# Where tiles start inside a 128-byte line: heads' tiles on the line, feed-forward weights 96 bytes past it, in a decoder layer

### What does this kernel compute?

```python
def reference(x, ctx_1024, ...):                       # x (4, 512, 512), ctx (4, 512, 256), all float32
    # 1. causal self-attention, 16 heads of 128, with rotary embedding
    h = layernorm(x)
    q, k = rope(heads(h @ Wq)), rope(heads(h @ Wk)); v = heads(h @ Wv)
    attn = softmax(where(causal, -1e30, q @ k.T / sqrt(128)))
    x = x + merge(attn @ v) @ Wo                        # Wo (2048, 512)
    # 2. attention weights made of the context alone, applied to the features of x
    query, key = ctx_1024 @ Wq2.T + bq, ctx_1024 @ Wk2.T + bk
    x = x + einsum('bln,bmn->blm', layernorm(x), softmax(query @ key.T))
    # 3. gated feed-forward, 4096 wide, weights in 4-bit codes with one scale for 32 values
    h = layernorm(x)
    gate, up = h @ dequant(Wg).T, h @ dequant(Wu).T
    return x + (gelu_tanh(gate) * up) @ dequant(Wd).T
```

### Which lines change?

`place` gets a parameter `past`. A tile of 1,024 bytes or more (per partition) now starts at the next address that is `past` bytes above a multiple of 128; smaller tiles go on as before. `past` is 0 for all but the feed-forward weights and gated tiles (`w_hi`, `w_lo`, `w_f`, `gated`, `g_hi`, `g_lo`), where it is 96.

Before, the stretch begins at a multiple of 128 (1,152 here), and everything up to `rope_t` has a size that is a multiple of 128. The small tiles behind it take 608 bytes, which is 4 x 128 + 96. All later tiles have sizes that are multiples of 128, so they all lay 96 bytes past one. So the tiles come to lie like this, as address modulo 128:

| tiles | before | after |
|---|---|---|
| x, x_others, xT, xn, xe, ident, mask, rope_t | 0 | 0 |
| swap, turned, qk, prob, pT, c, v, wqk_raw, wo_raw, wh, wv | 96 | 0 |
| value, packed, bits, scales_gu, scales_dn, cx, xw | 96 | 0 |
| w_hi, w_lo, w_f, gated, g_hi, g_lo | 96 | 96 |

No instruction, no wait and no order is changed.

```diff
+LINE, FFN_PAST = 128, 96
-        def place(name, shape, dt):
+        def place(name, shape, dt, past=0):
             size = int(np.prod(shape[1:])) * (1 if dt in (FP8, U8) else 4)
+            if size >= 1024:
+                cursor[0] = (cursor[0] - past + LINE - 1) // LINE * LINE + past
             t = nc.alloc_sbuf_tensor_at(name, shape, dt, offset=cursor[0])
...
         wqk_raw = place("wqk_raw", [P, 2, 2, KC * HD], F32)
+        cursor[0] += FFN_PAST
         raw_end = cursor[0]
...
-        w_hi[0], w_lo[0] = place("w0_hi", [P, 3, 2, D], F32R), place("w0_lo", [P, 3, 2, D], F32R)
-        w_f = place("w_f", [P, 3, 2, D], F32)
+        w_hi[0], w_lo[0] = place("w0_hi", [P, 3, 2, D], F32R, FFN_PAST), place("w0_lo", [P, 3, 2, D], F32R, FFN_PAST)
+        w_f = place("w_f", [P, 3, 2, D], F32, FFN_PAST)
...
-        w_hi[1], w_lo[1] = place("w1_hi", [P, 3, 2, D], F32R), place("w1_lo", [P, 3, 2, D], F32R)
+        w_hi[1], w_lo[1] = place("w1_hi", [P, 3, 2, D], F32R, FFN_PAST), place("w1_lo", [P, 3, 2, D], F32R, FFN_PAST)
...
-        gated = place("gated", [P, 2, 2 * Q], F32)
-        g_hi, g_lo = place("g_hi", [P, 2, 2 * Q], F32R), place("g_lo", [P, 2, 2 * Q], F32R)
+        gated = place("gated", [P, 2, 2 * Q], F32, FFN_PAST)
+        g_hi, g_lo = place("g_hi", [P, 2, 2 * Q], F32R, FFN_PAST), place("g_lo", [P, 2, 2 * Q], F32R, FFN_PAST)
```

### What does the profiler show before the change?

How to read it: one execution, slowest core, us unless ns; L and a number is a source line. 1 busy time by engine, 2 the same in 40 slices (tenths; PEclk the granted TensorE clock), 3 DMA queues, 4 the chain that set the end, 5 groups by cost and what they waited for, 6 DMA issues and landing times.

```text
span 355.8 us, 5990 instructions; the slowest of 8 cores (354.8 to 355.8 us)
## 1 busy us (share of the span) xinstructions
PE 348.5 (98%) x2142; PEld 306.6 (86%) x2142; DVE 312.6 (88%) x634; ACT 201.1 (57%) x351; POOL 83.0 (23%) x57
## 2 busy tenths in 40 slices
PE   8999999999999999999999999999999999999996
PEld 8778788888888888887777689989999999999995
DVE  5898989889898788887799797999999999999973
ACT  3347566765576655754776746544555554455530
POOL 0053455423553224430568300000000000000000
PEclk9999999999999999999999999999999999999999
DMA  6997634446424465114101000101010101100001
GB/s 173 303 245 151 201 98 123 71 132 135 117 68 135 112 166 143 55 37 113 47 5 61 1 2 0 59 31 31 29 32 29 32 29 46 40 34 1 2 0 59
DMA packets 13853, 28.04 MB, mean 79 GB/s; under 512 B 1664, under 2 KB 4480, under 8 KB 13824
## 3 DMA queue, kind: packets, MB, share of 16 engines
q1 hardware_dynamic: 13824, 27.66, 28.6%
HBM read 27.13 MB, written 0.52 MB: 78 GB/s over the span
## 4 chain that ended last, share of the span: by engine, by line
PE 87%; DVE 6%; DMA 3%; issue 2%; SPq 1%; ACT 1%; DVEq 0%
PE bank L449 22%; PE bank L450 22%; PE bank L451 22%; PE bank L536 3%; DMA wv_raw<-wv_in 3%; PE bank L583 2%; PE bank L711 2%; PE bank L564 2%; PE bank L565 2%; PE bank L567 2%; DVE w_f L1189 1%; PE bank L599 1%; PE bank L588 1%; PE bank L578 1%; PE bank L579 1%
## 5 line engine op out<-in xcount | busy, mean ns | idle before, releaser
L802 ACT ACTIVATE w_hi<-w_f 128x1024 fp32r<-128x1024 f32 x48 | 50.9, 1061 | 42.9 <-DVE w_f L1189 41.9
L450 PE MATMUL bank<-xT,w_hi 128*128 128x256 f32 x240 | 67.5, 281 | 0.0
L449 PE MATMUL bank<-xT,w_hi 128*128 128x256 f32 x240 | 67.5, 281 | 0.0
L451 PE MATMUL bank<-xT,w_lo 128*128 128x256 f32 x240 | 67.4, 281 | 0.0
L404 POOL TENSOR_TENSOR wh_lo<-wqk_raw,wh_hi 128x1024 fp32r<-128x1024 f32 x15 | 36.0, 2402 | 109.0 <-ACT wh_hi L802 90.8
L1198 DVE TENSOR_TENSOR w_lo<-w_f,w_hi 128x1024 fp32r<-128x1024 f32 x46 | 54.6, 1213 | 0.5 <-ACT w_hi L802 0.5
L449 PEld LDWEIGHTS bank<-xT,w_hi 128*128 128x128 f32 x240 | 45.3, 189 | 0.5
L450 PEld LDWEIGHTS bank<-xT,w_hi 128*128 128x128 f32 x240 | 45.2, 188 | 0.5
L451 PEld LDWEIGHTS bank<-xT,w_lo 128*128 128x128 f32 x240 | 45.4, 189 | 0.0
L449 PE MATMUL bank<-xT,wh_hi 128*128 128x256 f32 (+1 forms) x132 | 44.1, 334 | 0.5 <-DVE wh_lo L1072 0.3
L451 PE MATMUL bank<-xT,wh_lo 128*128 128x256 f32 (+1 forms) x132 | 44.2, 335 | 0.0
(11 more groups left out here) (153 smaller groups left out, 808.9 us busy)
## 6 DMA issues: line engine op xcount, KB each, us to landing
wqk_raw<-wqk_in SPq DMA_DIRECT2D x16, 512.0 KB, 3.7
wv_raw<-wv_in SPq DMA_DIRECT2D x16, 256.0 KB, 6.5
wo_raw<-wo_in SPq DMA_DIRECT2D x16, 256.0 KB, 4.4
scales_gu<-scales_gu_in SPq DMA_DIRECT2D x16, 256.0 KB, 3.2
packed<-codes_in SPq DMA_DIRECT2D x15, 192.0 KB, 5.9
x<-x_in SPq DMA_DIRECT2D x2, 256.0 KB, 3.0
x_others<-x_in SPq DMA_DIRECT2D x2, 256.0 KB, 9.5
rope_t<-rope_in SPq DMA_DIRECT2D x1, 512.0 KB, 9.9
```

Source lines behind the costliest of these rows:

```text
L449: pe.matmul(dst, hi, rhi, start=first, stop=False)
L450: pe.matmul(dst, hi, rlo, start=False, stop=False)
L451: return pe.matmul(dst, lo, rhi, start=False, stop=last)
L802: act.activation(dst, src, ACT.Copy).then_inc(done, 1)
```

### How fast was the old version?

| | |
|---|---|
| median of 3 runs (lowest to highest) | 380.55 us (358.03 to 400.81) |
| the profiled execution: time, span of the slowest core | 357.83 us, 355.8 us |
| spans of the 8 cores | 354.8 to 355.8 us, mean granted clock 0.999 to 1.000 |
| TensorE matmul, busy | 348.5 us, 98% of the span, 2142 matmuls |
| TensorE weight load, busy | 306.6 us, 86% |
| VectorE busy | 312.6 us, 88% |
| ScalarE, GpSimd busy | 201.1 us (57%), 83.0 us (23%) |
| chain that ended last | TensorE 87%, VectorE 6%, DMA 3% |

### What was predicted before the run?

The prediction took TensorE as the bound where the change acts. At most 1.1 us from shorter matmuls and an estimated 0.3 us from sooner weights gave 0 to 1.4 us, likeliest 0.3: 357.83 becomes 357.5 us, range 353 to 378.

### What happened to the run time?

The edit hardly moved the run time (-0.22%).

The kernel after takes 356.94 us (median of 22 runs, 356.45 to 358.07); over the same 22 rounds the kernel before has a median of 357.73 us. The ratio is 0.9978, 95% interval 0.9971 to 0.9984: a gain of about 0.8 us, which is real and small. (The 380.55 us of the first table is the median of three runs, two of which were disturbed; the comparison leaves such runs out.)

What follows compares the result with a forecast made beforehand.

Steps and rivals of the forecast that it cites:

- No change beyond 2%: Whole kernel: the time stays within 2% of before, chance 0.84; faster by over 2% got 0.10, slower 0.06.
- 3.5 us of idle time: First 200 us: TensorE has no matmul in flight for only 3.5 us, the most that sooner-landing weights could save.
- forecast 0 to 1.4 us: Whole kernel: summed gain from shorter matmuls in the heads and sooner-landing raw weights, likeliest about 0.3 us.
- The price of the old placement, 0 to 1 ns an instruction: Matmuls of the first 200 us: the 96 bytes cost 0 to 1 ns each, at most 1.1 us over 1,092.
- VectorE's 686 and 687 ns: VectorE subtractions of 512 values: 686 ns with SBUF tiles at 0, 687 with all at 96, supporting almost no price.
- The transfers, 0.3 us: Raw weights landing sooner at aligned addresses: an estimated gain of 0.3 us, at most 3.5.
- The feed-forward tiles keep their 96 bytes and add nothing: Feed-forward: its tiles stay 96 bytes past a multiple of 128, so no gain or loss was counted there.
- The way to the slower side, 7 ns on each of 1,092 matmuls: First 200 us: engines' tiles meeting more often add 7.6 us, giving 365.4 us; slower by over 2% had chance 0.06.

### Why the outcome was as it was, and where the prediction was right and wrong

**The main cause.** The change moves the heads' split weights to another distance from the tiles that stream past them, and that distance, not the multiple of 128, changes how close TensorE starts one matmul behind the other. Before, the projection weights lie 96 bytes past a multiple of 256 from xT, and the twelve 512-column matmuls of a key projection take 2.812 us. After, they lie at distance 0, the steps settle at 226 to 227 ns, and the twelve take 2.767 us. Over the 144 such matmuls between 45 and 186 us this is 0.58 us, of 0.68 us that the heads gain and 0.8 us that the kernel gains; the value products give 0.25 us more, and the other products of the heads take about 0.15 us back. Two runs show that it is the distance. With all tiles moved up by 128 bytes together, no stretch changed by more than 0.01 us. With xT moved too, so that it lay as far from the projection weights as in the kernel after and nothing that the key projections read lay on a multiple of 128, they took 2.73 us and the heads gained 1.24 us.

**No change beyond 2%: right.** The forecast was 357.5 us, within 2% of before, with 0.84 for that; measured were 356.94 us and a ratio of 0.9978 (0.9971 to 0.9984). Its frame held: TensorE is the limit in the heads, nothing is added or taken away, and only the length of a matmul or 3.5 us of idle time could pay. That the gain of 0.8 us fell inside the forecast 0 to 1.4 us is in part luck: it came from a term that the prediction put near nothing, and other placements of the same tiles gained 1.24 us in the heads or lost 1.00 us in the feed-forward.

**The price of the old placement, 0 to 1 ns an instruction: wrong.** It is 3.75 ns on each matmul of a key projection (45 ns over 12), and it has either sign elsewhere: the 256-column query projections went from about 1.425 to 1.433 us for 12. The step that failed is the comparison of two kinds of matmul, one with both operands on multiples of 128 (384 ns) and one with both 96 bytes past one (385 ns). The rows were read rightly, but they couldn't show the price, for two reasons. Both pairs lie at distance 0 modulo 256, so the deciding quantity was held constant. And both kinds are plain float32, which didn't react to the distance either: when the run with xT moved put the operands of the first kind 96 bytes apart, they kept their 384 ns, and 216 ns from start to start. The products that react are the split ones. The prediction said that its rows had no case of split operands both at 0 modulo 128; a pair that would have told was in the trace all the same, at other addresses. In the kernel before, the down products read w_hi and g_hi at distance 0 and take 2.74 us for twelve split matmuls of 512 columns, and the key projections, at distance 96, take 2.81 us for twelve of the same shape.

**VectorE's 686 and 687 ns: right, and beside the point.** After, the same subtractions take 684 and 686 ns. No row of VectorE shows a price of the placement.

**The transfers, 0.3 us: not shown.** Up to 45 us the kernel after is 0.14 us ahead, but the cores differ there by 0.20 us, and runs with quite different placements lay there between 0.34 us ahead and 0.01 us behind. Nothing can be put down to landings at aligned addresses.

**"The feed-forward tiles keep their 96 bytes and add nothing": wrong in its reason, and nearly right in its sum.** They keep their remainder modulo 128 and lose their distances modulo 256. The odd chunks' weights move by 128 bytes against xT, and their gate and up products fall from 5.70 to 5.60 us; but they also come to lie 128 bytes off the gated tiles, and their down products rise from 2.74 to 2.80 us. The even chunks' weights move by 256 and keep 5.70 us for gate and up, and their down products take 2.75 to 2.77 us. The net is 0.17 us between 222 and 347 us, less 0.10 us that the last down product loses behind that. That cancellation is why the feed-forward looks untouched.

**The way to the slower side, 7 ns on each of 1,092 matmuls: the size was near, the form was not.** Steps of split 512-column matmuls do differ by up to 14 ns (227 against 241), yet never all at once and of one sign. The worst placement tried, with all tiles on multiples of 128, took 358.10 us, ratio 1.0011.

**Why not more.** Where the pace improves most, another limit is near. With the weights 128 bytes further from xT, gate and up fell by 0.1 us in each of 14 chunks, and the feed-forward as a whole by 0.37 us: in 6 of 14 down products of core 0 the first step grew from 0.24 to 0.34 us, with the gated tile's low part ready only 0.05 us ahead, where it had been ready 0.24 us ahead in the kernel before. VectorE, which makes it, was busy for 85.00 of 85.00 us in both kernels.

**What stays open.** Why the distance matters wasn't measured directly. The trace shows weight loads running beside the matmuls in all these stretches (PEld busy 43.7 of 50 us while PE is busy 50), so the reads of the two operands meeting is a possible reason, and is only argued; that plain float32 didn't react stays unexplained too. The Trainium skill, "TensorE: Matmul & The Clock Gate", in "Step-by-step: what each phase is for", gives TensorE two independent read ports, one for the streaming operand and one for the weight load. The trace agrees that the two overlap; all the same the pace of the split products changed with the distance of the two addresses, from 2.81 to 2.77 us for twelve matmuls. The same page of the Trainium skill, under "Back-to-back issue gap", gives N/2.4 + 2.5 ns for an isolated matmul, 216 ns for 512 columns, and about 131 ns for 512 columns in a stream of weight loads and matmuls. Here, with the granted clock at 1.00 and a weight load for each matmul, the steady pace was 227 ns at best and 228 to 241 ns at other distances, so for this stream the measurement stands against the 131 ns. Not tried was the placement that these numbers suggest: heads' weights at distance 0 of xT, feed-forward weights at 224, gated tiles at 0 of these.

### What carries over to other kernels?

When TensorE is busy without a break, compare the starts of successive matmuls, not their durations, and compare the mean step of a whole product: for 512 columns the step that settled was the best, for 256 columns the one that settled (120 ns) was among the worst. Try tiles at other distances from each other, in steps of 32 bytes up to 256, before trying "aligned" addresses; the sizes at stake here were 1 to 3% of a matmul and under 1% of the kernel. And when rows are to show that a quantity has no price, look for a pair of rows of the very kind of instruction that the kernel spends its time on, in which the thing that the hardware may see, here the difference of two addresses, is really different.

### What did the runs show of the hardware that was not expected?

- The sum of the steps can repeat to about 1 ns across eight cores, ten heads and separate executions with the same distances (2811 to 2812 ns for the twelve matmuls before and again with all tiles moved by 128 bytes).
- Plain float32 matmuls of 256 columns start 216 ns apart with their operands at distance 0 and with them 96 bytes apart; the split products, in fp32r, react to such a distance (12 matmuls of a value product: 2.88 us with the moving tile 96 bytes further, 2.83 to 2.86 us at 0). Other distances weren't tried for plain float32.
- Two different products have the same steps at the same distance: at 128 both a key projection and a down product go through 230 233 (232) 241 232 231 232 228 230 232.
- The steps carry a memory. With the same distances of xT and wh a key projection took 2.77 us in the kernel after and 2.73 us with xT moved too; the former passes through 235 233 236 224 231 236 228 232 231 before it settles at 227, the latter through 232 231. The scores ahead of it took 1.06 and 1.05 us. In the kernel after itself the last three heads take 2.72, 2.75 and 2.75 us at the same distances.
- Some distances never settle: at 96 the 256-column products of gate and up cycle through 116 117 119 122 120 ns, at 224 they keep to 116 and 117 or cycle through 113 116 118 120 (most odd chunks of the kernel after), at 0 they stand at 120. The best distance is another one for 256 than for 512 columns.
- 256 bytes more change nothing for gate and up (5.70 us before and in the even chunks after), 128 do (5.60 us in the odd chunks).
